# Bias by pre-filled accumulator banks, and key products on GpSimd, in the projection stage of a decoder layer

## Chip, core and metric

The kernel runs on one NeuronCore of a Trainium2 chip. The metric is device time in microseconds (us) of one execution. Names of engines in the rows: PE is TensorE (PEld its weight loads, PEq its sequencer), DVE is VectorE, ACT is ScalarE, POOL is GpSimd, SP is SyncE, which here only issues DMAs. "L602" is line 602 of the kernel before.

## What is computed

One decoder layer, on 4 x 1024 tokens of width 512 in f32: attention over a sparse set of keys, then a mixture of experts. Cut to what the change touches:

```
x = layernorm(hidden)                        # 4096 rows of 512
q = x @ Wq + bq    # 16 heads of 32           k = x @ Wk + bk    # 8 heads of 32
v = x @ Wv + bv    # 8 heads of 32
q = q * cos + rotate_half(q) * sin            # likewise k
routing = sigmoid(x @ Wr + br); idx = top_k(routing, 409)     # per batch row and head
out = softmax(where(mask(idx), q @ k.T / sqrt(32), -inf)) @ v # then @ Wo + bo, residual, experts
```

## The kernel before

Stages follow one another, with a barrier of all engines between them: `normalise_and_route` (to about 74 us of the span) lays down the normalised rows, transposed and split into a high and a low f32r part; `project_and_rank` (about 74 to 301 us) is the stage of this change; `attend` and the feed-forward part fill the rest.

`project_and_rank` walks over 32 tiles of 128 tokens. For tile n, PE makes two accumulated products: `project(n, 0)` for queries into the bank `pq[n % 2]`, and `project(n, 1)` for keys and values (256 columns each) into `pkv[n % 2]`. Each is 13 matmuls of 512 columns: one that adds the bias (a bf16 matrix `qkv_bias` whose first three rows sum to the bias, times ones, L641), then 12 for high x high, high x low and low x high over four chunks (L643 to L645). Between and behind them PE turns the rotated queries of tile n-2 (`turn`, four transposes into `pt`, L654) and subtracts their high part (`subtract_high`, L659).

The other engines each follow an order written out by hand and wait on counters:

- DVE: `multiply(n)` makes queries times cosine and sine (L505, twice) and keys times cosine and sine (L508, twice), all four read from PSUM; then some rounds of `rank` (L491, L493, L495), which pick eight largest routing values per round. 52 rounds are spread over tiles 0 to 23: three in tiles 0, 6, 12 and 18, two in the others. At tile 25 (`MERGE`) it merges two ranked halves (L528 to L540), at tile 27 it writes the row indices.
- POOL: `rotate(n)` (L602, twice: 16 query and 8 key heads in one instruction, 384 elements a row), `low_k(n-1)` (L608), and at tiles 27 to 31 the gathers of key rows for the first attention group by those indices: 3, 3, 3, 3 and 1 indirect DMAs (L136).
- ACT: `high_q(n-2)`, `high_k(n-1)`, `low_q(n-2)`, and `copy_v(n)`, which moves the values from `pkv` to the row buffer `kvrow` once tile n-2 has been stored from there.
- SP: `store(n-2)`: the high queries, the low queries, then the key and value row; at tile 24, behind `store(22)`, two small DMAs that the merge needs (`late_best`, `late_at`, L478 and L479).

The bias matrix was prepared in the stage ahead (`split_bias`, `store_rows`, `place_rows`, `zero`).

Of the kernel before, what the change touches and what calls it, by code (L numbers as in the profile page):

```python
# [37 lines left out]
class Projection:  # L38


    def __init__(self, nc, region, name, columns):
        self.nc, self.name, self.columns = nc, name, columns
        self.high = region(f"{name}_high", [P, KD, columns], F32R)
        self.low = region(f"{name}_low", [P, KD, columns], F32R)
        self.bias = region(f"{name}_bias", [P, columns], BF16)
# [3 lines left out]
    def open(self, region, name, sem):  # L49

        each = self.columns // P
        self.raw = region(f"{name}_raw", [P, KD, self.columns])
        self.whole = region(f"{name}_whole", [P, each])
        self.part = region(f"{name}_part", [P, 3, each], BF16)
        self.raw_in, self.whole_in, self.zeroed = sem(f"{name}_raw_in"), sem(f"{name}_whole_in"), sem(f"{name}_zeroed")
        self.step, self.rows_out, self.rows_in = sem(f"{name}_step"), sem(f"{name}_rows_out"), sem(f"{name}_rows_in")
        self.high_done, self.low_done = sem(f"{name}_high_done"), sem(f"{name}_low_done")

    def load(self, sp, weights, biases):

# [87 lines left out]
def normalise_and_route(nc, t, qkv, ahead, xt, cs, region, over_sixth, over_seventh):  # L148
# [3 lines left out]
    with ExitStack() as ctx:  # L152
# [10 lines left out]
        lg = region("a_lg", [HEADS, 2, HALF])  # L163
# [11 lines left out]
        ident_in, wr_zeroed, wr_in, br_in, cs_in = (sem(f"a_{n}") for n in ("ident_in", "wr_zeroed", "wr_in", "br_in", "cs_in"))  # L175
# [17 lines left out]
        def _(sp):  # L193
# [4 lines left out]
            qkv.load(sp, [t["wq"], t["wk"], t["wv"]], [t["bq"], t["bk"], t["bv"]])  # L198
            for n in range(BLOCKS):
# [10 lines left out]
                sp.dma_start(t["lg"][n // 2, :, n % 2 * HALF:(n % 2 + 1) * HALF], lg[:, n % 2]).then_inc(ahead.lg_stored, 16)  # L210
            sp.wait_ge(qkv.rows_in, 16)
# [3 lines left out]
        def _(pool):  # L215
# [7 lines left out]
            qkv.zero(nc.gpsimd)  # L223
# [6 lines left out]
        def _(dve):  # L230
# [36 lines left out]
            for n in range(BLOCKS):  # L267
# [7 lines left out]
                if n == 2:  # L275
                    qkv.split_bias(dve)

        @block.scalar
        def _(act):
# [32 lines left out]
            for n in range(BLOCKS):  # L312
# [3 lines left out]
                if n == 7:  # L316

                    act.wait_ge(qkv.low_done, KD)
                    act.wait_ge(qkv.rows_out, 16)
# [70 lines left out]
def project_and_rank(nc, t, qkv, ahead, xt, cs, region, overlay):  # L390
# [9 lines left out]
    with ExitStack() as ctx:  # L400
# [6 lines left out]
        wh, wl, bias3, ones = qkv.high, qkv.low, qkv.bias, qkv.ones  # L407
# [25 lines left out]
        q_projected, kv_projected, v_copied = sem("b_q_projected"), sem("b_kv_projected"), sem("b_v_copied")  # L433
        q_multiplied, k_multiplied, rotated = sem("b_q_multiplied"), sem("b_k_multiplied"), sem("b_rotated")
# [11 lines left out]
        def _(sp):  # L446
            def store(n):
                u = n % 2
                b, j = divmod(n, S // P)
                sp.wait_ge(qh_done, n + 1)  # L450
                sp.dma_start(t["qh"][b, :, :, j * P:(j + 1) * P].rearrange("g p c -> p g c"),
                             qh[:, u].bitcast(F32).rearrange("p (g c) -> p g c", c=P)).then_inc(q_stored[u], 16)
                sp.wait_ge(ql_done, n + 1)
                sp.dma_start(t["ql"][b, :, :, j * P:(j + 1) * P].rearrange("g p c -> p g c"),
                             ql[:, u].bitcast(F32).rearrange("p (g c) -> p g c", c=P)).then_inc(q_stored[u], 16)
                sp.wait_ge(kl_done, n + 1)
                sp.wait_ge(v_copied, n + 1)
                sp.dma_start(kv[n], kvrow[:, u]).then_inc(kv_stored[u], 16)

# [24 lines left out]
        def _(dve):  # L484
# [12 lines left out]
            def multiply(n):  # L497

                u, j = n % 2, n % (S // P)
                table = lambda part, many: cs[:, j, part:part + 1, :].broadcast_to([P, many, DH])  # L500
                dve.wait_ge(q_projected, n + 1)
                if n >= 2:
                    dve.wait_ge(rotated, 2 * n - 2)
                for part, to in enumerate((qkc, qks)):
                    nc.vector.tensor_tensor(heads(to[:, u, 0:D]), heads(pq[u][:]), table(part, HEADS), ALU.mult).then_inc(q_multiplied, 1)  # L505
# [45 lines left out]
        def _(act):  # L551
            def copy_v(n):
                u = n % 2
                act.wait_ge(k_multiplied, 2 * n + 2)
                if n >= 2:
                    act.wait_ge(kv_stored[u], 16 * (n // 2))
                nc.scalar.copy(kvrow[:, u, :, 3 * DH:], heads(pkv[u][:, D // 2:])).then_inc(v_copied, 1)

            def high_k(n):
                u = n % 2  # L560
                act.wait_ge(rotated, 2 * n + 2)
# [15 lines left out]
            nc.scalar.activation(minus[:], ident[:], ACT.Copy, scale=-1.0).then_inc(minus_set, 1)  # L577
            for n in range(TILES):
                if n >= 2:
                    high_q(n - 2)  # L580
                if n:
# [3 lines left out]
                copy_v(n)  # L585
            high_q(TILES - 2)
            low_q(TILES - 2)
            high_k(TILES - 1)
            high_q(TILES - 1)
# [3 lines left out]
        def _(pool):  # L593
            def rotate(n):
                u = n % 2
                pool.wait_ge(q_multiplied, 2 * n + 2)
                pool.wait_ge(k_multiplied, 2 * n + 2)
                if n >= 2:
                    pool.wait_ge(turned, n - 1)
                    pool.wait_ge(kl_done, n - 1)  # L600
                for a, b in ((0, DH // 2), (DH // 2, 0)):
                    nc.gpsimd.tensor_tensor(heads(rot[:, u])[:, :, a:a + DH // 2], heads(qkc[:, u])[:, :, a:a + DH // 2],  # L602
                                            heads(qks[:, u])[:, :, b:b + DH // 2], ALU.add).then_inc(rotated, 1)
# [25 lines left out]
        def _(pe):  # L629
            def project(n, part):  # L630
# [4 lines left out]
                if n >= 2:  # L635
                    if part == 0:
                        pe.wait_ge(q_multiplied, 2 * n - 2)
                    else:
                        pe.wait_ge(v_copied, n - 1)
                cols = slice(part * D, (part + 1) * D)  # L640
                nc.tensor.matmul(out[:], ones[:], bias3[:, cols], start=True, stop=False)  # L641
                for k in range(KD):
                    nc.tensor.matmul(out[:], xt.high[a][:, k, rows], wh[:, k, cols], start=False, stop=False)  # L643
                    nc.tensor.matmul(out[:], xt.high[a][:, k, rows], wl[:, k, cols], start=False, stop=False)
# [1399 lines left out]
```

## Time and profile before

| | us |
|---|---|
| median of 3 runs | 1940.16 (1936.25 to 1944.2) |
| the profiled execution, its own time | 1940.02 |
| its span in the profile | 1938.2 |
| the stage `project_and_rank` in it | 74.6 to 300.98 |
| PE busy over the whole span | 1809.4 (93%) |
| DVE, ACT, POOL busy | 1354.6, 965.3, 779.2 |

Shares over the whole span mix stages with different limits, so the stage is read by its own stretches and its order of events. A timeline row gives the start, the length, the engine and line, the operation, what is written and read, and a count, and in brackets how long the engine sat idle before it and for what. Consecutive instructions of an engine overlap a little: the distance of two starts is what one costs in a queue without waits, its length is what somebody who waits for it sees.

### The profile page before, as it was taken

The numbers are of one execution on the slowest core, as the hardware profiler recorded it, in microseconds if no ns is written. First come the engines' busy times: TensorE is split into PE (matmuls) and PEld (weight loads), VectorE is DVE, ScalarE is ACT, GpSimd is POOL, SyncE is SP. The second block draws the span as 40 slices with busy tenths as digits, with TensorE's granted clock in tenths as the row PEclk, the third lists the DMA queues.
The fourth block names the chain that finished last, engine by engine and source line by source line (L and its number), as shares of the span: only waits on it lengthen the run. The fifth ranks groups of instructions, "written<-read, shape, count | busy, mean of one in ns | idle before, by whom it ended". The sixth has DMA issues, their size and how long they took to land. (4 is left out here: it accounts for less than half of the span.)

```text
span 1938.2 us, 27972 instructions
## 1 busy us (share of the span) xinstructions
PE 1809.4 (93%) x10120; PEld 1393.1 (72%) x10149; DVE 1354.6 (70%) x2426; ACT 965.3 (50%) x1810; POOL 779.2 (40%) x652
## 2 busy tenths in 40 slices
PE   6899997999999999996996699999999999989997
PEld 5677774555555555544664699999999999989996
DVE  7699955656655566543898786777777777777774
ACT  5423323555555555652453323656556656555653
POOL 4235466666665666530000122333433433333332
PEclk8999996999999999998998899999999999999998
DMA  6144565344334433305785723788898988988884
GB/s 219 25 166 153 177 191 151 87 90 93 77 89 100 90 88 80 80 26 199 261 289 194 241 39 87 243 271 251 258 277 252 278 246 264 269 239 252 264 254 84
DMA packets 170566, 338.98 MB, mean 175 GB/s; under 512 B 23511, under 2 KB 76378, under 8 KB 160797
## 3 DMA queue, kind: packets, MB, share of 16 engines
q1 hardware_dynamic: 144124, 279.39, 45.4%
q0 software_dynamic: 25600, 57.70, 14.3%
q8 instruction: 82, 1.34, 0.3%
q14 instruction: 56, 0.45, 0.1%
q10 hardware_dynamic: 704, 0.10, 0.0%
HBM read 239.62 MB, written 95.20 MB: 173 GB/s over the span
## 5 line engine op out<-in xcount | busy, mean ns | idle before, releaser
L864 DVE TENSOR_REDUCE c_mx<-c_unit 128x2 f32<-128x832 f32 x256 | 253.1, 1021 | 211.3 <-PE c_unit L1023 210.9
L948 ACT ACTIVATE c_e<-c_ps 128x512 f32<-128x512 f32 x416 | 244.7, 602 | 238.3 <-PE c_ps L1037 210.9
L1630 DVE TENSOR_TENSOR f_w_low<-f_raw,f_w_high 128x704 fp32r<-128x704 f32 x256 | 222.4, 916 | 58.1 <-ACT f_w_high L1759 58.1
L833 POOL TENSOR_TENSOR c_es<-c_e 128x512 f32<-128x512 f32 x128 | 163.9, 1302 | 164.9 <-ACT c_e L948 164.9
L136 POOL DMA_INDIRECT ahead_rows<-kv_scratch,ahead_rowidx x208 | 199.0, 957 | 58.4 <-issue 54.9
L1597 POOL DMA_INDIRECT out<-f_y,f_row_at x64 | 116.5, 1821 | 250.9 <-DMA out<-f_y,f_row_at 115.9
L1759 ACT CAST f_w_high<-f_raw 128x704 fp32r<-128x704 f32 x256 | 185.4, 783 | 55.7 <-PE f_up L1835 55.7
L1582 POOL TENSOR_TENSOR f_xs_low<-f_xraw,f_xs_high 128x512 fp32r<-128x512 f32 x32 | 45.7, 1429 | 302.4 <-ACT f_xs_high L1751 285.3
L1779 ACT ACTIVATE f_silu<-f_up 128x352 f32<-128x352 f32 x128 | 59.4, 464 | 203.1 <-PE f_up L1835 203.1
L1635 DVE TENSOR_TENSOR f_w_low<-f_raw,f_w_high 128x512 fp32r<-128x512 f32 (+1 forms) x192 | 134.4, 720 | 21.9 <-ACT f_w_high L1767 21.7
L1835 PE MATMUL f_up<-f_sup_high,f_xs_high 128*128 128x352 f32 x512 | 129.8, 335 | 20.7 <-DVE f_sup_low L1620 15.4
L1597 POOL DMA_INDIRECT out<-f_z,f_token_at x32 | 53.2, 1663 | 182.6 <-DMA out<-f_y,f_row_at 131.5
L1835 PE MATMUL f_up<-f_sup_low,f_xs_high 128*128 128x352 f32 x512 | 125.5, 327 | 0.0
L1835 PE MATMUL f_up<-f_w_high,f_xr_high 128*128 128x352 f32 x512 | 125.5, 326 | 0.0
L1835 PE MATMUL f_up<-f_sup_high,f_xs_low 128*128 128x352 f32 x512 | 125.4, 326 | 0.0
L1767 ACT CAST f_w_high<-f_raw 128x512 fp32r<-128x512 f32 (+1 forms) x192 | 114.2, 626 | 21.2 <-PE f_py L1872 19.1
L1835 PE MATMUL f_up<-f_w_high,f_xr_low 128*128 128x352 f32 x512 | 123.8, 323 | 0.0
L1835 PE MATMUL f_up<-f_w_low,f_xr_high 128*128 128x352 f32 x512 | 123.8, 323 | 0.0
L602 POOL TENSOR_TENSOR b_rot<-b_qkc,b_qks 128x384 f32<-128x384 f32 x64 | 65.2, 1040 | 122.1 <-DVE b_qks L508 122.0
L1686 DVE TENSOR_TENSOR f_h<-f_silu,f_up 128x352 f32<-128x352 f32 x128 | 66.2, 517 | 65.9 <-ACT f_silu L1779 64.5
L1835 PEld LDWEIGHTS f_up<-f_sup_high,f_xs_high 128*128 128x128 f32 x512 | 89.3, 192 | 23.1 <-issue 21.5
L1056 PE MATMUL c_pout<-c_e,c_v 128*32 128x512 f32 x768 | 95.7, 600 | 0.0
(237 smaller groups left out, 4517.6 us busy)
## 6 DMA issues: line engine op xcount, KB each, us to landing
f_raw<-w SPq DMA_DIRECT2D x64, 1408.0 KB, 6.7
f_raw<-w SPq DMA_DIRECT2D x64, 512.0 KB, 7.3
kv_scratch<-b_kvrow SPq DMA_DIRECT2D x32, 512.0 KB, 3.2
f_raw<-w SPq DMA_DIRECT2D x64, 192.0 KB, 8.7
qh_scratch<-b_qh SPq DMA_DIRECT2D x32, 256.0 KB, 2.3
ql_scratch<-b_ql SPq DMA_DIRECT2D x32, 256.0 KB, 2.3
ahead_q<-qh_scratch SPq DMA_DIRECT2D x32, 256.0 KB, 4.3
c_q<-qh_scratch SPq DMA_DIRECT2D x32, 256.0 KB, 5.2
```

What stands on the lines that cost most here:

```text
L136: nc.gpsimd.indirect_dma_start(self.rows[:, g % 2, n], None, t["kv"][0:(g * 4 // HEADS + 1) * S * KV_HEADS], bass.IndirectOffsetOnAxis(sel ...
L833: nc.gpsimd.tensor_tensor(es[:, u, j], e[:, u, j], e[:, u, 4 + j], ALU.add).then_inc(added, 1)
L864: nc.vector.tensor_reduce(mx[:, h, 2 * m:2 * m + 2, j], unit_of("scores", g, h, p)[:, :, 0:SLOTS], AX_X, ALU.max).then_inc(s1_read, 1)
L948: nc.scalar.activation(e[:, tt % 2, n], ps[at % 2][:], ACT.Exp, scale=SCALE).then_inc(exp_done, 1)
L1056: nc.tensor.matmul(pout[head_rows(j), :], v[:, s, j * FULL + c], e[:, tt % 2, 4 * c + j], start=(c == 0), stop=False)
L1597: nc.gpsimd.indirect_dma_start(t["out"], bass.IndirectOffsetOnAxis(rows[:, what[1]:what[1] + 1], 0), source, None, compute_op=ALU.add).the ...
L1630: nc.vector.tensor_tensor(w13[1][:, at], raw13[:, r % 2, k], w13[0][:, at].bitcast(F32), ALU.subtract).then_inc(w13_low, 1)
L1635: nc.vector.tensor_tensor(w2[1][rows, at], raw2[rows, r % 2, c], w2[0][rows, at].bitcast(F32), ALU.subtract).then_inc(w2_low, 1)
L1686: nc.vector.tensor_tensor(h[:, i % 2, 0:INTER], silu[:, i % 2], up[i % 2][:, 1, 0:INTER], ALU.mult).then_inc(h_done, 1)
L1759: nc.scalar.copy(w13[0][:, chunk % RING13], raw13[:, r % 2, k]).then_inc(w13_high, 1)
L1767: nc.scalar.copy(w2[0][rows, chunk % RING2], raw2[rows, r % 2, c]).then_inc(w2_high, 1)
L1835: done = nc.tensor.matmul(up[i % 2][:, part, 0:INTER], x, w[:, cols], start=first, stop=last)
```

## The change

The bias matmuls go. The biases are loaded once, broadcast to all partitions, as f32 into a buffer `wide` (named qkv_bias). ACT copies it into each bank ahead of its 12 products (`fill_q`, `fill_kv`), which then all accumulate. Four matmuls at the start of the stage (`opened`, one per bank) write each bank once before its first fill. ACT's `copy_v` becomes `copy_kv`: it moves keys and values to `kvrow`; POOL multiplies the keys from there (`multiply_k`), and rotates queries and keys apart (`rotate_q`, `rotate_k`). SP stores the key and value row ahead of the query rows, and at the end ACT takes the last queries ahead of the last keys. In the stage ahead, the preparation of the bias matrix goes, and the routing buffer `lg` is single. The diff, cut to its core:

```diff
@@ normalise_and_route, sync
-                    qkv.store_rows(sp)
-                if n == SLOTS:
-                    qkv.place_rows(sp)
+                    at = 0
+                    for bias in (t["bq"], t["bk"], t["bv"]):
+                        sp.dma_start(wide[:, at:at + bias.shape[0]], bias.rearrange("(o n) -> o n", o=1).broadcast_to([P, bias.shape[0]])).then_inc(wide_in, 16)
+                        at += bias.shape[0]
@@ project_and_rank, sync, store(n)
-                sp.wait_ge(qh_done, n + 1)
-                sp.dma_start(t["qh"][b, :, :, j * P:(j + 1) * P].rearrange("g p c -> p g c"),
-                             qh[:, u].bitcast(F32).rearrange("p (g c) -> p g c", c=P)).then_inc(q_stored[u], 16)
-                sp.wait_ge(ql_done, n + 1)
-                sp.dma_start(t["ql"][b, :, :, j * P:(j + 1) * P].rearrange("g p c -> p g c"),
-                             ql[:, u].bitcast(F32).rearrange("p (g c) -> p g c", c=P)).then_inc(q_stored[u], 16)
                 sp.wait_ge(kl_done, n + 1)
-                sp.wait_ge(v_copied, n + 1)
+                sp.wait_ge(kv_copied, n + 1)
                 sp.dma_start(kv[n], kvrow[:, u]).then_inc(kv_stored[u], 16)
+                for name, tile, done in (("qh", qh, qh_done), ("ql", ql, ql_done)):
+                    sp.wait_ge(done, n + 1)
+                    sp.dma_start(t[name][b, :, :, j * P:(j + 1) * P].rearrange("g p c -> p g c"),
+                                 tile[:, u].bitcast(F32).rearrange("p (g c) -> p g c", c=P)).then_inc(q_stored[u], 16)
@@ vector, multiply(n)
-                dve.wait_ge(kv_projected, n + 1)
-                for part, to in enumerate((qkc, qks)):
-                    nc.vector.tensor_tensor(heads(to[:, u, D:QK]), heads(pkv[u][:, 0:D // 2]), table(part, KV_HEADS), ALU.mult).then_inc(k_multiplied, 1)
@@ scalar
+            def fill_q(n):
+                if n < 2:
+                    act.wait_ge(opened, 4)
+                else:
+                    act.wait_ge(q_multiplied, 2 * n - 2)
+                nc.scalar.copy(pq[n % 2][:], wide[:, 0:D]).then_inc(q_filled, 1)
+            def fill_kv(n):
+                if n >= 2:
+                    act.wait_ge(kv_copied, n - 1)
+                nc.scalar.copy(pkv[n % 2][:], wide[:, D:]).then_inc(kv_filled, 1)
             for n in range(TILES):
                 if n >= 2:
                     high_q(n - 2)
+                if 2 <= n + 1 < TILES:
+                    fill_q(n + 1)
+                    fill_kv(n + 1)
@@ gpsimd
             for n in range(TILES):
-                rotate(n)
+                rotate_q(n)
                 if n:
                     low_k(n - 1)
+                multiply_k(n)
+                rotate_k(n)
@@ tensor, project(n, part)
-                nc.tensor.matmul(out[:], ones[:], bias3[:, cols], start=True, stop=False)
+                pe.wait_ge(kv_filled if part else q_filled, n + 1)
+            for bank in (*pq, *pkv):
+                nc.tensor.matmul(bank[:], wh[:, 0, 0:P], wh[:, 0, 0:D], start=True, stop=True).then_inc(opened, 1)
```

POOL's queue at a tile that also gathers (tile 28), before; the numbers behind a name are partitions, heads and elements:

```order
L602 TENSOR_TENSOR b_rot<-b_qkc,b_qks 128x24x16 x2
L608 TENSOR_TENSOR b_kvrow<-b_rot,b_kvrow 128x8x32
L136 DMA ahead_rows<-kv_scratch,ahead_rowidx 128x128 x3
L602 TENSOR_TENSOR b_rot<-b_qkc,b_qks 128x24x16 x2
L608 TENSOR_TENSOR b_kvrow<-b_rot,b_kvrow 128x8x32
```

and with the change, from the same place (its lines are those of the changed kernel; L630 are the key products, L615 the rotations, L641 `low_k`, L144 the gathers):

```order
L615 TENSOR_TENSOR b_rot<-b_qkc,b_qks 128x16x16 x2
L641 TENSOR_TENSOR b_kvrow<-b_rot,b_kvrow 128x8x32
L630 TENSOR_TENSOR b_qkc<-b_kvrow,cs 128x256
L630 TENSOR_TENSOR b_qks<-b_kvrow,cs 128x256
L615 TENSOR_TENSOR b_rot<-b_qkc,b_qks 128x8x16 x2
L144 DMA ahead_rows<-kv_scratch,ahead_rowidx 128x128 x3
L615 TENSOR_TENSOR b_rot<-b_qkc,b_qks 128x16x16 x2
L641 TENSOR_TENSOR b_kvrow<-b_rot,b_kvrow 128x8x32
```

A tile on POOL has gone from three instructions to seven, and the gathers stand behind the tile's key rotation.

ACT's queue over one tile in the middle of the stage, before (L571 `high_q`, L563 `high_k`, L575 `low_q`, L557 `copy_v`):

```order
L571 CAST b_qh<-b_pt 128x512
L563 CAST b_kvrow<-b_rot 128x8x64
L575 CAST b_ql<-b_pt 128x512
L557 COPY b_kvrow<-b_pkv 128x8x32
L571 CAST b_qh<-b_pt 128x512
```

and with the change (L583 `high_q`, L557 and L562 the fills, L575 `high_k`, L587 `low_q`, L569 `copy_kv`):

```order
L583 CAST b_qh<-b_pt 128x512
L557 COPY b_pq<-qkv_bias 128x512
L562 COPY b_pkv<-qkv_bias 128x512
L575 CAST b_kvrow<-b_rot 128x8x64
L587 CAST b_ql<-b_pt 128x512
L569 COPY b_kvrow<-b_pkv 128x8x64
L583 CAST b_qh<-b_pt 128x512
```

Two fills stand behind `high_q` and ahead of `high_k`, and the last copy takes 512 columns instead of 256.

## Rows read from the trace of the kernel before

**Rows 1.** Busy us in a stretch: sum, PE, PEld, DVE, ACT, POOL; clock; DMA.
```profile
150.00:200.00 50.00, 50.00 (x232) 39.63 (x235) 48.62 (x112) 14.86 (x30) 24.82 (x24) 1.00 0.48 161
```

**Rows 2.** Timeline of PE over one tile.
```profile
121.02 0.39 PE L659 MATMUL b_pt<-b_qh,b_minus 128*128 128x512 f32 x1
...
121.25 0.39 PE L641 MATMUL b_pq<-qkv_bias,qkv_ones 128*128 128x512 bf16 x1
...
121.70 0.39 PE L644 MATMUL b_pq<-qkv_low,xt_high 128*128 128x512 f32 x1
...
127.66 0.39 PE L659 MATMUL b_pt<-b_qh,b_minus 128*128 128x512 f32 x1
```

**Rows 3.** Timeline of DVE from one tile to the next but one.
```profile
121.61 0.68 DVE L505 TENSOR_TENSOR b_qkc<-b_pq,cs 128x512 f32<-128x512 f32 x1
...
122.80 0.41 DVE L508 TENSOR_TENSOR b_qkc<-b_pkv,cs 128x256 f32<-128x256 f32 x1
...
123.46 0.68 DVE L491 MAX8 b_best<-b_lg 128x8 f32<-128x512 f32 x1
...
130.28 0.68 DVE L505 TENSOR_TENSOR b_qkc<-b_pq,cs 128x512 f32<-128x512 f32 x1
...
136.64 0.68 DVE L505 TENSOR_TENSOR b_qkc<-b_pq,cs 128x512 f32<-128x512 f32 x1
```

**Rows 4.** Groups by shape, 74 to 300 us: busy, mean ns, idle before.
```profile
L602 POOL TENSOR_TENSOR b_rot<-b_qkc,b_qks 128x384 f32<-128x384 f32 x64 | 65.2, 1040 | 122.1 <-DVE b_qks L508 122.0
L608 POOL TENSOR_TENSOR b_kvrow<-b_rot,b_kvrow 128x256 fp32r<-128x256 f32 x32 | 23.8, 745 | 2.3 <-ACT b_kvrow L563 2.3
L563 ACT CAST b_kvrow<-b_rot 128x512 fp32r<-128x512 f32 x32 | 20.0, 626 | 12.0 <-POOL b_rot L602 11.7
L508 DVE TENSOR_TENSOR b_qkc<-b_pkv,cs 128x256 f32<-128x256 f32 x32 | 13.4, 418 | 14.1 <-PE b_pkv L645 14.1
```

**Rows 5.** Timeline of PE at the start of the stage, and at tile 2.
```profile
75.41 0.63 PE L644 MATMUL b_pq<-qkv_low,xt_high 128*128 128x512 f32 x1
...
75.84 0.63 PE L645 MATMUL b_pq<-qkv_high,xt_low 128*128 128x512 f32 x1
...
77.95 0.40 PE L644 MATMUL b_pq<-qkv_low,xt_high 128*128 128x512 f32 x1
...
88.08 0.10 PEld L641 LDWEIGHTS b_pq<-qkv_bias,qkv_ones 128*128 128x128 bf16 x1 [0.26 <-issue]
```

**Rows 6.** Timeline of PE, SP and DVE around the merge.
```profile
241.57 0.39 PE L641 MATMUL b_pq<-qkv_bias,qkv_ones 128*128 128x512 bf16 x1
...
243.83 1.15 SPq L478 DMA_DIRECT2D b_late_best<-b_best  x1
...
249.50 1.04 DVE L528 TENSOR_TENSOR b_won<-b_best,b_late_best 64x409 f32<-64x409 f32 x1 [0.56 <-DMA b_late_at<-b_at]
...
254.88 0.69 DVE L505 TENSOR_TENSOR b_qkc<-b_pq,cs 128x512 f32<-128x512 f32 x1
```

**Rows 7.** Timeline of POOL, last group of three gathers and last rotation.
```profile
287.50 0.97 POOL L136 DMA_INDIRECT ahead_rows<-kv_scratch,ahead_rowidx  x1 [0.16 <-POOL b_kvrow L608]
...
290.99 1.96 POOL L602 TENSOR_TENSOR b_rot<-b_qkc,b_qks 128x384 f32<-128x384 f32 x2
```

**Rows 8.** Timeline of SP's queue: its last DMA of the stage.
```profile
299.41 0.66 SPq L458 DMA_DIRECT2D kv_scratch<-b_kvrow  x1
```

**Rows 9.** Timeline of DVE and POOL at places where both work.
```profile
123.68 1.98 POOL L602 TENSOR_TENSOR b_rot<-b_qkc,b_qks 128x384 f32<-128x384 f32 x2 [3.67 <-DVE b_qks L508]
...
28.51 0.16 DVE L251 SCALAR_TENSOR_TENSOR a_offset<-a_mv,a_rs 128x4 f32<-128x4 f32 x1
...
34.67 2.40 POOL L78 TENSOR_TENSOR qkv_low<-a_qkv_raw,qkv_high 128x1024 fp32r<-128x1024 f32 x1 [4.02 <-ACT qkv_high L73]
...
34.81 2.27 DVE L251 SCALAR_TENSOR_TENSOR a_offset<-a_mv,a_rs 128x4 f32<-128x4 f32 x1
...
276.08 2.26 POOL L136 DMA_INDIRECT ahead_rows<-kv_scratch,ahead_rowidx  x1 [0.30 <-issue]
```

More of the change, by code:

```diff
@@ L405, in sem @@
             return used[-1]
-        wh, wl, bias3, ones = qkv.high, qkv.low, qkv.bias, qkv.ones
+        wh, wl = qkv.high, qkv.low
         ident = ahead.ident
@@ L577, in _ @@
             nc.scalar.activation(minus[:], ident[:], ACT.Copy, scale=-1.0).then_inc(minus_set, 1)
+            for n in range(2):
+                fill_q(n)
+                fill_kv(n)
             for n in range(TILES):
@@ L584, in _ @@
                     low_q(n - 2)
-                copy_v(n)
+                copy_kv(n)
             high_q(TILES - 2)
             low_q(TILES - 2)
+            high_q(TILES - 1)
             high_k(TILES - 1)
-            high_q(TILES - 1)
             low_q(TILES - 1)
@@ L593, in _, with rotate, rotate_q, multiply_k @@
         def _(pool):
[L594 removed]
+            def rotate(n, cols, done):
                 u = n % 2
+                for a, b in ((0, DH // 2), (DH // 2, 0)):
+                    nc.gpsimd.tensor_tensor(heads(rot[:, u, cols])[:, :, a:a + DH // 2], heads(qkc[:, u, cols])[:, :, a:a + DH // 2],
+                                            heads(qks[:, u, cols])[:, :, b:b + DH // 2], ALU.add).then_inc(done, 1)
+            def rotate_q(n):
                 pool.wait_ge(q_multiplied, 2 * n + 2)
+                if n >= 2:
+                    pool.wait_ge(turned, n - 1)
+                rotate(n, slice(0, D), q_rotated)
+            def multiply_k(n):
+                u, j = n % 2, n % (S // P)
+                pool.wait_ge(kv_copied, n + 1)
+                if n >= 2:
+                    pool.wait_ge(k_rotated, 2 * n - 2)
+                for part, to in enumerate((qkc, qks)):
+                    nc.gpsimd.tensor_tensor(heads(to[:, u, D:QK]), kvrow[:, u, :, 2 * DH:3 * DH], cs[:, j, part:part + 1, :].broadcast_to([P, KV_HEADS, DH]), ALU.mult).then_inc(k_multiplied, 1)
+            def rotate_k(n):
                 pool.wait_ge(k_multiplied, 2 * n + 2)
                 if n >= 2:
[L599 removed]
                     pool.wait_ge(kl_done, n - 1)
[L601 to L603 removed]
+                rotate(n, slice(D, QK), k_rotated)
             def low_k(n):
@@ L634, in project @@
                 out, done = ((pq[u], q_projected), (pkv[u], kv_projected))[part]
[L635 to L639, printed above, removed]
+                pe.wait_ge(kv_filled if part else q_filled, n + 1)
                 cols = slice(part * D, (part + 1) * D)
-                nc.tensor.matmul(out[:], ones[:], bias3[:, cols], start=True, stop=False)
                 for k in range(KD):
-                    nc.tensor.matmul(out[:], xt.high[a][:, k, rows], wh[:, k, cols], start=False, stop=False)
-                    nc.tensor.matmul(out[:], xt.high[a][:, k, rows], wl[:, k, cols], start=False, stop=False)
-                    last = nc.tensor.matmul(out[:], xt.low[a][:, k, rows], wh[:, k, cols], start=False, stop=(k == KD - 1))
+                    for xk, w in ((xt.high, wh), (xt.high, wl), (xt.low, wh)):
+                        last = nc.tensor.matmul(out[:], xk[a][:, k, rows], w[:, k, cols], start=False, stop=True, skip_group_check=True)
                 last.then_inc(done, 1)
@@ L723, in attend @@
         wo.open(region, "c_wo", sem)
+        wo.open_bias(region, "c_wo", sem)
         es = sb("c_es", [P, 2, 4, HALF])
```

76 lines of the change are left out of this document (40 added, 36 removed).

## The prediction

> **What bounds the kernel now.** I first read the busy times by stretch, to see which engine fills the stage. In [rows 1] PE is busy for all of 50 us at the full clock (1.00, the 2.4 GHz level), but DVE is busy for 48.62 of them; ACT has 14.86 and POOL 24.82. So two engines stand close together, and a change on one of them alone would soon meet the other. The timelines say how close. PE's tile lasts 127.66 - 121.02 = 6.64 us [rows 2]. DVE's tile lasts 136.64 - 130.28 = 6.36 with two ranking rounds and 130.28 - 121.61 = 8.67 with three [rows 3]; over the 24 ranking tiles (20 and 4 of them) that is 161.9 / 24 = 6.75. DVE is even slightly the slower one there, and catches up after the ranking.
>
> Then I read the end of the stage, because a barrier follows and everything behind it starts there. Tile 25 starts on PE at 241.57 [rows 6], so seven tiles of 6.64 later, at about 288, its projections are through; but POOL gives out the last three gathers from 287.50 and starts the last rotation only at 290.99 [rows 7], and SP's last DMA stands at 299.41 [rows 8]; the next stage begins at 300.98. So in the last tiles POOL is the queue that ends last: a gather tile costs it 3.49 us for three gathers [rows 7] and about 2.8 for its arithmetic (two of 1.04 and one of 0.745 [rows 4]), 6.3 against PE's 6.64, and two held-up spells tip it over.
>
> **The change part by part.** The sum is made on the stage's own clock, and against the profiled execution's 1940.02, which is within 0.01% of the median 1940.16.
>
> *Bias products.* Two products last from 121.25 to 121.70 [rows 2], 0.225 each; a tile loses two, so PE's tile goes from 6.64 to 6.19. The fills that replace them are two ACT copies of 512 columns. The trace has none from SBUF to PSUM; the nearest is L563 with 0.626 [rows 4]. Between 0.3 and 1.2 (half and twice that) it makes no difference: ACT's tile goes from 14.86 / 50 x 6.64 = 2.0 us [rows 1] to 3.6 of 6.19 (two fills, and 256 more columns in the last copy). A fill stands right behind `high_q`, which can run when PE has done 12 products (2.8) and the four transposes (0.4); with 0.6 for each of the two the query fill ends at 4.4 of the tile ahead of the one that needs it, 1.8 us early. If that cover goes, PE waits for each fill, and turns and copies fall late behind it.
>
> *Start.* Now PE needs four opening matmuls and a fill. At the start its products run at half their pace: starts 0.43 apart, length 0.63; from 77.95 on lengths are 0.40 [rows 5]. Opening costs 3 x 0.43 + 0.63 = 1.9, fill and handover 0.75, less the 0.43 of the bias: 2.2 late. If the pace still rises at the same time, six of the products that were slow run fast, 6 x 0.2 = 1.2, and 1.0 is left. I take the middle, 1.6. Three more bias products are gone by tile 2, which started at 88.08 [rows 5]: 88.08 + 1.6 - 0.7 = 89.0.
>
> *Key products leave DVE.* They take 123.46 - 122.80 = 0.66 a tile [rows 3], so the tiles become 5.70 and 8.01, 6.09 on average, against PE's 6.19. DVE stays out of the way, by 0.1 a tile only.
>
> *Key products come to POOL, the rotation is split.* From 384 to 256 elements the length falls from 1.04 to 0.745 [rows 4], 0.295 for 128. So two query rotations (256 elements) cost 1.45, two key rotations (128) 0.85, `low_k` 0.73; a key product (256, heads strided, the tables repeated) is not in the trace, and lies between 0.418, what DVE takes for it, and 1.04, what POOL takes for half as much more; I take 0.74 by `low_k`, which has its size and its strides. That gives 4.5 a tile against 2.8. In the middle of the stage this is hidden in PE's 6.19. For the price of that product a rule bears on it: the Trainium skill, GPSIMD Engine Reference, Engine selection, says to do elementwise work on VectorE, since GpSimd is about two times slower on two inputs. By that the product would be an estimated 2 x 0.418 = 0.84, and twelve of them in the last tiles would add 1.2 us to the sum below.
>
> *The end, where it counts.* Tile 25 starts at 89.0 + 23 x 6.19 = 231.4 (241.57 before). The two DMAs for the merge follow the store of tile 22, 2.3 later (243.83 - 241.57), and the merge starts 5.7 behind that (249.50) and lasts 5.4 (to 254.88) [rows 6]: 239.4 to 244.8. I add 1.0, because POOL now works beside it (below): 245.8. Then come DVE's products of tile 26 (1.3), and POOL starts that tile at 247.1, later than PE is ready for it. From there POOL has no pause: six tiles x 4.5 = 27.0; four times three gathers at 3.49 and one more, 15.1; `low_k` of tile 31, 0.7; and 2.6 for two gathers or rotations held up while DVE copies the key picks, as the gather of 2.26 [rows 9] instead of 0.97 [rows 7]. That is 292.5. SP then gives out the row and both query rows (1.3), and the barrier takes 0.9, as from 299.41 + 0.66 to 300.98 [rows 8]: 294.7 for 300.98, a gain of 6.3. PE's projections would be through by 275 (89.0 + 30 x 6.19), and it waits: of some 13 us that PE saves, POOL's gather tiles (8 us each against 6.19) keep half.
>
> *Moved and nothing else.* The row stored ahead lets `copy_kv` go earlier; `low_k` decides it, and SP is not behind. The last keys behind the last queries: 0.6 of ACT, beside POOL's gathers. In the stage ahead, splitting the bias took DVE under 1 us, which lay beside ACT's copies that the next DVE step waits for anyway; the broadcast loads come at a time when the DMA queues have room; `lg` single adds a wait only for the second block, whose store is long done. Together 0; if they were not hidden, 1 us either way. The next stage starts with its own waits on DVE and POOL, as before.
>
> **DVE beside POOL.** A four-element DVE instruction with two SBUF inputs takes 0.16 alone and 2.27 when POOL's L78 runs, until that ends [rows 9]. The ranking is not touched: L491 takes 0.68 at 123.46 [rows 3] although POOL's rotation starts at 123.68 [rows 9]. The merge has such instructions, hence the 1.0 (bounds 0 and 2.4, POOL's work in that time). [...]
>
> **Rivals.**
> 1. *POOL is cheaper than I think.* Key products at 0.6 instead of 0.74 (-1.7), no waits at the merge (-1.0), one hold-up less (-1.3), a start of 1.0 (-0.6): 290.1, and 1929; with all hold-ups gone 1927.5. A whole gain (PE through at 275, 7 us for the last turns: 282.5, 1921.5) needs 2.7 a tile on POOL beside the gathers, which the rows of POOL exclude. For it: POOL's instructions overlap a little in its queue. 0.27.
> 2. *POOL is dearer:* key products at 1.04 (+3.6), gathers held up more, or the fills late once in a while: 1937 to 1945, no change. For it: that operand pattern was never run here. 0.13.
> 3. *DVE takes the bound back, and it is slower.* Its slack is 0.1 a tile. If POOL's key products held up the ranking as L78 held up L251, 0.74 a product, then 1.4 x 24 tiles, some 33 us, would come on top: 1967. It is slower than before from 0.37 a tile on, and by over 0.5% from 0.8. Against it stands the 0.68 above. 0.07.
>
> **How the numbers follow.** Forecast (0.53): the stage ends at about 294.7, 1940.0 - 6.3 = 1933.7, say 1933.5, with 1930.5 to 1937 for itself. The range for all cases takes in the start (1.0 to 2.2), the merge, the key product between 0.6 and 1.04: 1927 to 1941. Half a per cent (9.7 us) is about what a measurement of this kernel can tell from no change: 1930.5 and below is faster, to which rival 1 gives nearly all of its chance: 0.27. Slower by as much: rival 3, 0.07. The rest, 0.66, is no change that can be told.
>
> **What would show it.** PE's tile at 6.2 with no bias products; DVE's two-round tile at 5.7; POOL's seven instructions at 4.5 together; tile 25 at 231; POOL without a pause from 247 to 292, PE waiting several us for the last rotations; the next stage at 294.7. Wrong if PE waits for fills in the middle of the stage, if ranking instructions grow beyond 0.7, if the key product is far from 0.74, or if the next stage begins with a wait for the gathers, which now end only some 4 us ahead of it.

## The result, and the profile after

The changed kernel takes 1930.65 us (median of ten runs, 1924.79 to 1939.41) against 1942.57 for the kernel before in ten runs beside it: a ratio of 0.9944, with a 95% interval from 0.9928 to 0.9961. It is faster by 0.56%, 10.9 us (7.6 to 14.0). Forecast were 1933.5 us, a gain of 6.3, and no change that can be told. The time lies in the range; the gain is larger than forecast, and the interval leaves no room for no change.

The profiled execution of the changed kernel happens to be its slowest (1939.41), so the total of that trace shows nothing. Its stage does: it begins with a matmul at 74.68 (74.62 before), and the next stage begins at 293.69 (300.98 before, behind [rows 8]): 7.3 us sooner.

First the busy times by stretch, as in [rows 1] (us in the stretch, then PE, weight loads, DVE, ACT, POOL, the granted clock, the DMA share, GB/s):

```profile
150.00:200.00 50.00, 50.00 (x237) 41.37 (x236) 48.41 (x107) 26.59 (x51) 39.60 (x57) 1.00 0.52 171
...
250.00:300.00 50.00, 33.39 (x149) 25.83 (x147) 10.68 (x17) 17.51 (x36) 41.12 (x60) 0.83 0.59 173
```

The last stretch in the kernel before:

```profile
250.00:300.00 50.00, 41.56 (x190) 32.30 (x192) 20.87 (x41) 14.85 (x30) 34.17 (x35) 0.93 0.61 192
```

PE is still never idle in the middle, and DVE still close behind; POOL went from 24.82 to 39.60 of 50. In the last stretch PE had 42 of 50 and POOL 34; now PE has 33 and POOL 41 (6.3 us of that stretch already belong to the next stage): the order of the two has turned. The groups by shape between 100 and 225 give the prices that the prediction had to bound (busy us, mean ns, idle ahead):

```profile
L630 POOL TENSOR_TENSOR b_qks<-b_kvrow,cs 128x256 f32<-128x256 f32 x21 | 15.5, 740 | 0.0
...
L495 DVE MAX8 b_best<-b_lg 128x8 f32<-128x512 f32 x45 | 31.0, 690 | 0.8
...
L557 ACT COPY b_pq<-qkv_bias 128x512 f32<-128x512 f32 x21 | 12.5, 597 | 0.0
```

A key product costs POOL 0.74, a fill costs ACT 0.60, and the ranking's 0.69 did not grow (0.691 for the same instruction before). DVE's first product of the queries marks its tiles (start, length):

```profile
101.85 0.68 DVE L508 TENSOR_TENSOR b_qkc<-b_pq,cs 128x512 f32<-128x512 f32 x1
...
107.55 0.68 DVE L508 TENSOR_TENSOR b_qkc<-b_pq,cs 128x512 f32<-128x512 f32 x1
...
118.96 0.68 DVE L508 TENSOR_TENSOR b_qkc<-b_pq,cs 128x512 f32<-128x512 f32 x1
...
126.98 0.68 DVE L508 TENSOR_TENSOR b_qkc<-b_pq,cs 128x512 f32<-128x512 f32 x1
```

5.70 with two rounds, 8.02 with three: the forecast (5.70 and 8.01), for 6.36 and 8.67 in [rows 3]. The start on PE, which answers to [rows 5]:

```profile
74.68 1.15 PE L691 MATMUL b_pq<-qkv_high 128*128 128x512 f32 x2 [2.16 <-PEq L1961]
75.63 1.05 PE L691 MATMUL b_pkv<-qkv_high 128*128 128x512 f32 x2
77.37 0.80 PE L674 MATMUL b_pq<-qkv_high,xt_high 128*128 128x512 f32 x1 [0.68 <-ACT b_pq L557]
...
80.95 0.63 PE L674 MATMUL b_pq<-qkv_high,xt_low 128*128 128x512 f32 x1
81.37 0.48 PE L674 MATMUL b_pq<-qkv_high,xt_high 128*128 128x512 f32 x1
```

The opening lasts to 76.68, the fill costs a pause of 0.68, and the slow products of 0.63 last until 81.37, where those of before had ended at 77.95. The end of the stage, which answers to [rows 6 to 8], on PE, DVE, POOL and SP:

```profile
231.65 0.39 PE L674 MATMUL b_pq<-qkv_high,xt_high 128*128 128x512 f32 x1
```

```profile
237.96 0.58 DVE L528 TENSOR_TENSOR b_won<-b_best,b_late_best 64x409 f32<-64x409 f32 x1 [2.10 <-DMA b_late_at<-b_at]
...
242.46 0.68 DVE L508 TENSOR_TENSOR b_qkc<-b_pq,cs 128x512 f32<-128x512 f32 x1
```

```profile
243.81 1.42 POOL L615 TENSOR_TENSOR b_rot<-b_qkc,b_qks 128x256 f32<-128x256 f32 x2 [0.87 <-DVE b_qks L508]
...
248.83 1.43 POOL L615 TENSOR_TENSOR b_rot<-b_qkc,b_qks 128x256 f32<-128x256 f32 x2 [0.55 <-DVE b_qks L508]
...
252.05 0.73 POOL L630 TENSOR_TENSOR b_qkc<-b_kvrow,cs 128x256 f32<-128x256 f32 x1 [1.09 <-ACT b_kvrow L569]
...
254.60 1.96 POOL L144 DMA_INDIRECT ahead_rows<-kv_scratch,ahead_rowidx  x1 [0.17 <-issue]
...
261.20 2.04 POOL L630 TENSOR_TENSOR b_qkc<-b_kvrow,cs 128x256 f32<-128x256 f32 x1
...
290.23 0.73 POOL L641 TENSOR_TENSOR b_kvrow<-b_rot,b_kvrow 128x256 fp32r<-128x256 f32 x1
```

```profile
291.85 0.90 SPq L461 DMA_DIRECT2D ql_scratch<-b_ql  x1
293.69 0.32 SPq L140 DMA_DIRECT2D c_q<-qh_scratch  x1
```

Tile 25 starts at 231.65, 9.9 us sooner than before; PE's tiles are (231.65 - 90.33) / 23 = 6.14 long. The merge runs from 237.96 to 242.46. From the first gather on POOL's instructions stand end to end, with 0.3 between gathers, until 290.96. PE's waits in the stage from 100 on (total, times, longest) are two pairs, both in the last tiles:

```profile
PE b_pt L688 <- ACT b_qh L583: 5.1, 2, 4.4
PE b_pt L683 <- POOL b_rot L615: 4.6, 2, 2.5
```

### The profile page after: what moved, and what is told of

Same layout as the page of the kernel before. It is cut to its first block and busy times, and to the rows that moved or that the text cites. A ratio compares the mean times of both kernels' runs of the same rounds, so it can differ in the third digit from the quotient of the medians.

```text
span 1937.6 us, 28016 instructions
## 1 busy us (share of the span) xinstructions
PE 1800.3 (93%) x10077; PEld 1391.2 (72%) x10089; DVE 1327.1 (68%) x2357; ACT 1004.5 (52%) x1874; POOL 833.6 (43%) x778
## 5 line engine op out<-in xcount | busy, mean ns | idle before, releaser
L144 POOL DMA_INDIRECT ahead_rows<-kv_scratch,ahead_rowidx x208 | 198.6, 955 | 58.4 <-issue 55.3
L1800 ACT CAST f_w_high<-f_raw 128x512 fp32r<-128x512 f32 (+1 forms) x192 | 114.1, 626 | 24.3 <-PE f_py L1905 18.4
L615 POOL TENSOR_TENSOR b_rot<-b_qkc,b_qks 128x128 f32<-128x128 f32 (+1 forms) x128 | 74.0, 600 | 56.2 <-DVE b_qks L508 53.5
```

Of the source, the lines that this page charges most:

```text
L144: nc.gpsimd.indirect_dma_start(self.rows[:, g % 2, n], None, t["kv"][0:(g * 4 // HEADS + 1) * S * KV_HEADS], bass.IndirectOffsetOnAxis(sel ...
L615: nc.gpsimd.tensor_tensor(heads(rot[:, u, cols])[:, :, a:a + DH // 2], heads(qkc[:, u, cols])[:, :, a:a + DH // 2], heads(qks[:, u, cols]) ...
L1800: nc.scalar.copy(w2[0][rows, chunk % RING2], raw2[rows, r % 2, c]).then_inc(w2_high, 1)
```

## The experiments

Of each edit the core is shown; `...` stands for operands left out, and waits that only keep the order are left out too.

**Theory:** the two halves of the change need each other. Without the key products DVE leaves PE free to run at its own pace; without bias products that pace is 6.14. What is gained up to tile 25 is then partly given back, because POOL, now with 1.5 us of key products a tile, sets the end. **Rivals:** the gain is PE's alone and DVE was no bound; the end hangs on the merge, the gathers and SP, whatever POOL multiplies; POOL's work beside the ranking costs DVE.

All times in this table are from the stage's first matmul of the same profiled execution: the stage ahead ends up to 2.7 us apart from one execution to the next (73.82 to 76.52). Tile 2 and tile 25 are their first projections on PE, the last column is the next stage's first DMA. Each row is a single execution; how far they agree is seen at tile 2, where the six kernels that start as the changed one does lie between 15.55 and 15.69. Numbers 4 to 7, 9 and 10 were timed once, so only their stage is read.

| kernel | first matmul at | tile 2 | tile 25 | next stage |
|---|---|---|---|---|
| before | 74.62 | 13.50 | 166.95 | 226.36 |
| changed | 74.68 | 15.65 | 156.97 | 219.01 |
| 1 bias alone | 76.49 | 15.67 | 169.04 | 225.33 |
| 2 keys alone | 76.52 | 13.54 | 166.06 | 229.74 |
| 3 late keys on VectorE | 74.58 | 15.69 | 157.01 | 212.30 |
| 4 late keys twice | 74.92 | 15.55 | 156.85 | 226.43 |
| 5 middle keys twice | 75.58 | 15.67 | 156.98 | 219.03 |
| 6 fill each bank | 75.06 | 12.17 | 153.48 | 215.54 |
| 7 casts on ScalarE | 74.88 | 15.63 | 156.94 | 216.94 |
| 8 three edits | 75.06 | 12.16 | 153.46 | 206.75 |
| 9 no pause | 74.91 | 14.05 | 155.36 | 217.48 |
| 10 number 6 again | 73.82 | 13.47 | 154.78 | 216.92 |

**1. Bias alone.** The key products back on DVE; `copy_kv` becomes the copy of values alone, behind them, and one rotation takes queries and keys:

```
 multiply(n), DVE:
+    dve.wait_ge(kv_projected, n + 1)
+    for part, to in enumerate((qkc, qks)):
+        nc.vector.tensor_tensor(heads(to[:, u, D:QK]), heads(pkv[u][:, 0:D // 2]), ...).then_inc(k_multiplied, 1)
 copy_kv(n), ACT:
-    act.wait_ge(kv_projected, n + 1)
+    act.wait_ge(k_multiplied, 2 * n + 2)
 GpSimd:
-    multiply_k(n), rotate_k(n)
```

> The changed kernel with one part undone: VectorE multiplies the keys again, out of the bank, and GpSimd rotates queries and keys in one piece; the fills stay and the bias products stay away. Theory (DVE stands close behind PE, so the bias edit alone meets it): DVE's tiles are 6.36 and 8.67 again, 6.75 on average over the 24 ranking tiles, against PE's 6.19, so PE waits for DVE in the middle of the stage (through the fills) and tile 25 starts on PE at 239 to 242 us, as before (241.57) or little ahead. Behind the ranking PE gains 0.45 a tile, and POOL needs 6.3 for a gather tile: the next stage begins at 298 to 301, 0 to 3 us ahead of before. Rival (DVE was no bound, the gain is PE's alone): tile 25 at 231 to 233, and the next stage at 285 to 290, since POOL's tail is short again.

Measured: ratio 0.999 (0.9968 to 1.0012), which can't be told from no change; the stage is 1.0 us shorter than before. Tile 25 comes at 245.53, beyond the 239 to 242 given, though that stage began 1.9 us late: from its first matmul it takes 2.1 more than before, which is the start's price. Two tile starts and the wait between them on PE, and the one ACT copy that it goes back to:

```profile
129.59 0.50 PE L663 MATMUL b_pq<-qkv_high,xt_high 128*128 128x512 f32 x1
...
137.78 0.50 PE L677 MATMUL b_pt<-b_qh,b_minus 128*128 128x512 f32 x1 [1.96 <-ACT b_qh L586]
138.27 0.79 PE L663 MATMUL b_pq<-qkv_high,xt_high 128*128 128x512 f32 x1
```

```profile
136.87 0.37 ACT L572 COPY b_kvrow<-b_pkv 128x256 f32<-128x256 f32 x1 [5.45 <-DVE b_qks L511]
137.14 0.59 ACT L586 CAST b_qh<-b_pt 128x512 fp32r<-128x512 f32 x1
```

PE's tile is 8.68 long here, DVE's three-round tile to the hundredth (8.68, from 126.21 to 134.89 by its first products). ACT waits 5.45 us for DVE's key product, which stands behind three ranking rounds; its cast of the queries stands behind that wait, and PE waits for the cast. From tile 2 to tile 25 PE's mean tile is 6.67, as before (6.67), and not 6.14. So DVE sets PE's pace, through ACT, and the rival (285 to 290) falls.

**2. Keys alone.** The kernel before, with GpSimd's key products, the split rotation, ScalarE's copy of keys and values and the new order of stores; the bias products stay:

```
 multiply(n), DVE:
-    two tensor_tensor over the keys
 GpSimd:
-    rotate(n); low_k(n - 1)
+    rotate_q(n); low_k(n - 1); multiply_k(n); rotate_k(n)
```

> The kernel before with the other part alone: GpSimd multiplies the keys and rotates them apart, ScalarE copies keys and values, the stores are in the changed order; the bias products stay. Theory (PE sets the middle, POOL sets the end): PE's tile stays 6.64 and tile 25 starts at 241 to 242; from there to the next stage POOL needs what it needs in the changed kernel, 293.7 - 231.5 = 62.2 us, so the next stage begins at about 303.7, 2.7 us later than before, and the whole is 0.1 to 0.2 per cent slower. Rival (POOL's extra work hides in the waits of the last tiles): the next stage at 299 to 301. Second rival (the merge and the gathers go by a fixed chain behind tile 24): 300 to 302.

Measured: ratio 1.0022 (1.0004 to 1.004), slower; the stage is 3.4 us longer than before (2.7 forecast). From tile 25 to the next stage it takes 63.7, the changed kernel 62.0; 1.3 of the difference are PE's slower tiles up to the first gather (24.3 us behind tile 25 for 23.0), the rest lies behind it.

So one half gives 1.0 us, the other costs 3.4, and the two together give 7.3.

**3 and 4. Late keys on VectorE; late keys twice.** In tiles 26 to 31 the key products go to DVE, which has nothing to rank there; or GpSimd does each of them a second time:

```
 number 3: multiply(n), DVE:
+    if n >= MERGE + 1:
+        dve.wait_ge(kv_projected, n + 1)
+        for part, to in enumerate((qkc, qks)):
+            nc.vector.tensor_tensor(heads(to[:, u, D:QK]), heads(pkv[u][:, 0:D // 2]), ...).then_inc(k_by_vector, 1)
 and copy_kv(n) waits for k_by_vector from there on
 number 4: multiply_k(n), GpSimd:
+    if MERGE + 1 <= n:
+        the same two tensor_tensor ahead of them, then_inc(k_again, 1)
```

> The changed kernel, but in tiles 26 to 31, behind the merge, VectorE multiplies the keys out of the bank, as it did before. Theory (POOL's 1.5 us of key products a tile are what keeps half of PE's gain): POOL has 12 products of 0.74 less, 8.9 us; a gather tile costs it 3.0 + 3.5 = 6.5 against PE's 6.19, so the next stage begins at 284.5 to 287 (293.7 in the changed kernel), and the whole is some 7 to 9 us below the changed kernel, 1921 to 1924. Rival (the end hangs on the merge, the gathers and SP, not on the key products): next stage at 291 to 294. Second rival (DVE is held up beside POOL's gathers, and POOL waits for DVE instead): 288 to 291.

> The changed kernel with a second, identical pair of key products on GpSimd in tiles 26 to 31 (12 products of 0.74). Theory (POOL has no pause from the merge on): the next stage begins 8.5 to 9.5 us later, at 302 to 303. Rival (the products lie beside waits): 293.7 to 297.

Measured: number 3 ends the stage at 286.88, 6.7 us sooner than the changed kernel, and takes 0.9928 of the kernel before (0.9899 to 0.9958); number 4 ends it 7.4 later. Both have the sign and nearly the size forecast (number 3 ends where forecast, but its 1925.1 us lie above the 1921 to 1924 given; number 4 was given 8.5 to 9.5), so the rival with a fixed chain falls. Products in a row start 0.69 apart on POOL, not 0.74: twelve are 8.3. Of these number 4 hides 0.8 in a wait for ACT ahead of tile 27's products, which shrinks from 1.09 to 0.27, and 0.55 in the wait ahead of tile 27's rotation, which goes; two rotations held up beside DVE's copies cost it 0.6 more than the two hold-ups of the changed kernel. Number 3 loses 0.9 ahead of the first gather (252.77 for 254.60), where POOL then waits for DVE, and 0.9 from POOL's last instruction to the next stage, 0.5 of them on SP's last DMA (1.38 for 0.90). One tile of number 3 on POOL:

```profile
265.32 1.43 POOL L624 TENSOR_TENSOR b_rot<-b_qkc,b_qks 128x256 f32<-128x256 f32 x2
...
268.43 0.97 POOL L144 DMA_INDIRECT ahead_rows<-kv_scratch,ahead_rowidx  x1 [0.16 <-issue]
...
271.91 1.43 POOL L624 TENSOR_TENSOR b_rot<-b_qkc,b_qks 128x256 f32<-128x256 f32 x2
```

6.59 with gathers, against 8.1 in the changed kernel (from 268.54 to 276.66 there) and 6.14 on PE: POOL is still the longer of the two.

**5. Middle keys twice.** The second pair in tiles 2 to 23 (`2 <= n` and `n < MERGE - 1` in place of the condition of number 4):

> The changed kernel with a second, identical pair of key products on GpSimd in tiles 2 to 23, beside the ranking (44 products of 0.74). Theory (POOL has room in the middle and does not touch the ranking): POOL's tile goes from 4.5 to 6.0 us, still under PE's 6.15, the ranking instructions stay at 0.68 to 0.69 us, tile 25 starts 156.5 to 158 us behind the stage's first matmul (157.0 in the changed kernel) and the next stage begins at most 1 us later. Rival (VectorE is held up by GpSimd's work): ranking instructions above 0.75, and tile 25 later by 10 us and more.

The stage takes 219.03 (219.01), tile 25 comes at 156.98 (156.97). POOL's is the fifth of the busy times:

```profile
150.00:200.00 50.00, 50.00 (x237) 41.33 (x236) 48.43 (x106) 25.73 (x50) 49.37 (x73) 1.00 0.50 162
```

```profile
L495 DVE MAX8 b_best<-b_lg 128x8 f32<-128x512 f32 x45 | 31.1, 690 | 0.8
```

POOL is full, 49.37 of 50, and neither PE nor the ranking (690 ns again) notices. The third rival falls: the ranking doesn't slow down, even beside a POOL with no room left.

**7. Casts on ScalarE.** The two copies of the key picks, in tiles 28 and 29:

```
-    nc.vector.tensor_copy(ahead.kt[KeysAhead.MAXROW:P, s], pick_rows[KeysAhead.MAXROW:P])
+    nc.scalar.copy(ahead.kt[KeysAhead.MAXROW:P, n - MERGE - 3], pick_rows[KeysAhead.MAXROW:P])
```

> The changed kernel with the two copies of the key picks (32 x 2560, in tiles 28 and 29) on ScalarE instead of VectorE. Theory (VectorE's copies hold GpSimd's gather or product beside them): the two long ones, a gather of 1.96 and a product of 2.04, fall back to 0.97 and 0.73, and the next stage begins 2.0 to 2.4 us sooner, at 291.3 to 291.7 (293.7 in the changed kernel). Rival (a copy of this shape holds GpSimd from whichever engine): the same two hold-ups stay, 293.5 to 294.5.

```profile
254.78 1.20 POOL L144 DMA_INDIRECT ahead_rows<-kv_scratch,ahead_rowidx  x1 [0.17 <-issue]
...
258.52 1.45 POOL L613 TENSOR_TENSOR b_rot<-b_qkc,b_qks 128x256 f32<-128x256 f32 x2
259.91 0.74 POOL L639 TENSOR_TENSOR b_kvrow<-b_rot,b_kvrow 128x256 fp32r<-128x256 f32 x1
260.61 0.73 POOL L628 TENSOR_TENSOR b_qkc<-b_kvrow,cs 128x256 f32<-128x256 f32 x1
```

```profile
258.31 2.34 ACT L601 CAST ahead_kt<-b_pick_rows 32x2560 fp32r<-32x2560 f32 x1
```

The stage is 2.1 us shorter: the product of 2.04 is back at 0.73, the gather of 1.96 at 1.20. On ScalarE the copy takes 2.34, from 258.31 to 260.65, and the POOL instructions beside it have their usual length. The Trainium skill, SBUF — State Buffer, Who interferes with whom, names copies and casts of VectorE among the instructions that can keep GpSimd out for their whole length, and says that ScalarE waits for nobody. The runs agree: 1.3 and 0.8 us for the two hold-ups beside VectorE, and 2.33 and 2.34 us for the two copies on ScalarE, whatever POOL does beside them. The prediction had priced them at 2.6 together, from [rows 7, 9].

**6, 9 and 10. The start.** Each bank's fill behind its own opening (6, and 10 once more); or the opening as it is, with two matmuls more behind it (9):

```
 6: -    act.wait_ge(opened, 4)                    +    act.wait_ge(opened, 2 * n + 1)      fill_q, n < 2
                                                   +    act.wait_ge(opened, 2 * n + 2)      fill_kv, n < 2
    -    for bank in (*pq, *pkv):                  +    for bank in (pq[0], pkv[0], pq[1], pkv[1]):
 9: -    for bank in (*pq, *pkv):                  +    for bank in (*pq, *pkv, pkv[1], pkv[1]):
                                                   +    act.wait_ge(opened, 6)              fill_kv, n == 1
```

> The changed kernel with one thing different at the start: each bank's first fill waits for its own opening matmul alone, and the banks are opened in the order in which they are needed, so that ScalarE fills the first bank while PE opens the others. The changed kernel takes 15.6 us from the stage's first matmul to tile 2 (13.5 in the kernel before); its products stay at 0.63 until 4.0 us behind PE's pause of 0.68 us, those of before until 3.4 us behind the start. Theory A (the pause counts: PE's slow pace starts anew behind it): without a pause the pace rises 3.4 to 4 us behind the first opening matmul, and tile 2 starts at 13.2 to 13.8. Theory B (the slow pace has nothing to do with the pause, only the fill and the hand-over are saved): 0.7 less, 14.7 to 15.0. The end of the stage, which POOL sets behind the merge, moves by as much as tile 25 does.

> The changed kernel with two opening matmuls more, of the fourth bank again, so that PE is at work while ScalarE fills the first bank; the first fill still waits for the first four. In the changed kernel the granted clock falls to 0.50 just behind the first opening matmul and stays there for 6.6 us, across PE's pause of 0.68; in the kernel before it stays for 3.3. Theory A (the pause prolongs the low stretch): it ends after 3.3 us, and tile 2 starts 14.0 to 14.5 us behind the first matmul (15.6 in the changed kernel). Theory B (the opening itself does it, not the pause): the stretch is 6.6 long again, tile 2 at 15.5 to 16.0.

> The kernel with each bank's fill behind its own opening matmul, run once more. In its first run, and in the kernel with three edits, the granted clock did not fall at all at the start of the stage, where it fell in all runs with the other openings. If that follows from the edit: no fall again, tile 2 at 12.1 to 12.3 us behind the first matmul. If it was the chance of where the stage began: a fall of 3.3 us, and tile 2 at 13.2 to 14.0. In either case the next stage begins by the same amount sooner than in the changed kernel (219.0 us behind the stage's first matmul).

The granted clock, by microsecond, is the last figure but two. Of the changed kernel:

```profile
74.00:75.00 1.00, 0.32 (x1) 0.35 (x2) 0.00 (x0) 0.31 (x1) 0.00 (x0) 0.86 0.15 33
...
80.00:81.00 1.00, 1.00 (x4) 0.71 (x3) 0.00 (x0) 0.00 (x0) 0.00 (x0) 0.50 0.00 0
81.00:82.00 1.00, 1.00 (x5) 0.82 (x4) 0.00 (x0) 0.00 (x0) 0.00 (x0) 0.73 0.00 0
```

Of number 9:

```profile
75.00:76.00 1.00, 1.00 (x5) 0.78 (x6) 0.00 (x0) 0.20 (x1) 0.00 (x0) 0.92 0.00 0
...
79.00:80.00 1.00, 1.00 (x5) 0.77 (x5) 0.00 (x0) 0.00 (x0) 0.00 (x0) 0.88 0.00 0
```

Of number 6, and then of number 10:

```profile
75.00:76.00 1.00, 0.94 (x4) 0.67 (x4) 0.00 (x0) 0.75 (x2) 0.00 (x0) 1.00 0.00 0
```

```profile
74.00:75.00 1.00, 1.00 (x3) 0.75 (x3) 0.00 (x0) 0.70 (x3) 0.00 (x0) 0.53 0.00 0
...
77.00:78.00 1.00, 1.00 (x5) 0.77 (x5) 0.00 (x0) 0.00 (x0) 0.00 (x0) 0.76 0.01 0
```

Since there are two levels, 1.00 and 0.50 (2.4 and 1.2 GHz), the mean of a microsecond says where in it the clock changed: 0.86 puts the fall at 74.72, and 0.73 the rise at 81.54. So the changed kernel's low stretch lasts 6.8 us; that of number 9, where PE does not pause, from 75.84 to 79.24, 3.4, and that of number 10 from 74.06 to 77.48, 3.4 as well. In number 9 tile 2 comes at 14.05 for 15.65, although the first fill still waits for the same four matmuls. So it is the pause of 0.68 that keeps the low stretch on. The other executions divide the same way: 6.8 us in numbers 1, 3, 4, 5 and 7, which have the pause, and 3.4 in the kernel before and in number 2, which have none. Number 6 had no fall at all, which neither of its theories had foreseen; its repeat had one, and tile 2 at 13.47 as forecast for that case. So the edit alone does not spare a start the fall. Whether it makes that likelier is not shown: two of the three starts with it (6 and 8) escaped, and none of the nine others. The 2.2 us of number 10 are what the edit gives with the fall, and 1.3 more come when the fall stays out.

**8. Three edits together:** numbers 3, 6 and 7.

> The changed kernel with three edits together: key products of tiles 26 to 31 on VectorE, the fill of each bank behind its own opening matmul, the copies of the key picks on ScalarE. With the key products of the late tiles on VectorE alone the stage took 212.3 us (219.0 in the changed kernel, 226.4 before), and GpSimd's gather tiles took 6.6 against PE's 6.15. Theory (the terms add, until PE's own end binds): 2 us from the start and 2 from the copies, so the stage takes 208 to 209.5 us, and the whole some 17 us less than before, ratio 0.989 to 0.993. Rival (the copies on ScalarE come into the way of its fills and casts, or hold GpSimd all the same): 210 to 211.5, and PE waiting for fills in tiles 28 to 30.

Measured: 1921.65 us, 0.9887 of the kernel before (0.9863 to 0.9911). The stage takes 206.75, 19.6 us less than before; it is below the 208 given, and the clock did not fall in this execution either, which number 6 against number 10 puts at 1.4 us of the stage. POOL's tile with gathers is 6.60 (from 266.73 to 273.33), and from the first gather on POOL's instructions stand end to end, so POOL still sets the end. But PE no longer waits for POOL's rotations, and only 2.2 us for ACT's casts of the last queries (in the changed kernel 4.6 for rotations and 5.1 for casts):

```profile
PE b_pt L701 <- ACT b_qh L588: 2.2, 2, 1.3
```

## Why the prediction was right, and where it was off

*Bias products and fills.* Right: PE's tile is 6.14 (6.19 forecast, 1.05 us over 23 tiles), and PE waits for no fill behind the start.

*Key products leave DVE.* Right to 0.01 us a tile; number 1 shows that this slack is what the bias edit needs. The rows of PE alone (never idle before) would have hidden it.

*Key products on POOL.* 0.74 was right. The estimate by the rule of the Trainium skill, GPSIMD Engine Reference, Engine selection, was 0.84; the measured ratio to DVE's 0.418 [rows 4] is 1.77.

*Start.* Mis-sized: tile 2 came at 90.33 for 89.0, a price of 2.9 where 1.6 stood and 2.2 was the upper bound. The step that failed is when the pace rises: the lower bound had it "at the same time" as before, the upper one 2.2 later; the slow products ended 3.4 later (81.37 for 77.95), because the pause prolongs the low stretch (number 9).

*Merge.* Mis-sized the other way: it begins 6.3 behind tile 25 where 8.0 stood, and lasts 4.5 where 6.4 stood. DVE's rows of the merge, before and then changed (L528 before is in [rows 6], 1.04):

```profile
250.47 1.18 DVE L529 CAST b_early_key<-b_at 64x409 f32<-64x409 uint32 x1
251.57 0.89 DVE L530 TENSOR_SCALAR b_late_key<-b_late_at 64x409 f32<-64x409 uint32 x1
...
253.72 0.58 DVE L536 TENSOR_TENSOR b_early_key<-b_early_key,b_late_key 64x409 f32<-64x409 f32 x1
```

```profile
238.46 0.36 DVE L529 CAST b_early_key<-b_at 64x409 f32<-64x409 uint32 x1
238.74 0.36 DVE L530 TENSOR_SCALAR b_late_key<-b_late_at 64x409 f32<-64x409 uint32 x1
...
240.36 1.01 DVE L536 TENSOR_TENSOR b_early_key<-b_early_key,b_late_key 64x409 f32<-64x409 f32 x1
241.40 0.79 DVE L538 TENSOR_SCALAR b_keyf<-b_early_key,b_base 64x409 f32<-64x409 f32 x1
```

The 1.0 for POOL's work beside it was there: L536 and the two instructions behind it are 0.9 longer than before. What failed is the 5.4 taken as a merge without POOL: its first three instructions had run beside POOL's rotation and `low_k` and were 1.8 longer than they are now, so the 1.0 was added to a time that already held such a cost. It begins 1.7 sooner because the second of its DMAs, issued 3.6 behind tile 25 (3.5 before), lands 2.6 behind its issue, for 4.4 before; why it lands sooner stays open. So POOL starts tile 26 at 243.81, 3.3 before the forecast 247.1: the merge won 3.6 and PE's pace 1.05, the start lost 1.3.

*The end.* Right in kind: POOL sets it, and numbers 3 and 4 show it from both sides. "POOL has no pause" was wrong until 252: 1.8 us of waits (0.55, 1.09 and 0.17), so 47.15 for 45.4; from its last instruction to the next stage 2.7 for 2.2. Sum: -3.3 + 1.8 + 0.5 = -1.0, the next stage at 293.69 for 294.7. That the end came within 1.0 is in part luck: the start, the merge and POOL's waits were each off by 1.3 to 3.6, and the errors cancelled.

*Moved and nothing else; the next stage.* Right: the stage ahead ended as before, and the next one began as before, 7.3 sooner. Its last c_psm product is only 5.9 sooner (875.44 for 881.34), but from the stage's first DMA to there it takes between 579.4 and 581.8 in the twelve profiled executions, so the 1.4 between can't be told from chance.

*Rivals and chances.* Of the first the outcome came, faster by over half a per cent, which stood at 0.27, but not by its terms: key products at 0.74, hold-ups still 2.1, the merge held up by 0.9, a start of 2.9. No change that can be told, at 0.66, did not come; half a per cent was too coarse a bound, since ten runs of each kernel gave an interval of 0.17% to either side. The second and third fell, the third by number 5.

*What stays open.* The stage accounts for 7.3 of the 10.9 us measured (7.6 to 14.0), and the forecast of 6.3 for the whole lies below that interval. The feed-forward behind it takes from 857.0 to 868.6 us from its first matmul to the end in the twelve profiled executions (860.1 before, 865.7 changed, and both ends of that spread in kernels that don't touch it), so single traces can't tell whether a part of the rest is real. Numbers 1, 3 and 8 have the changed kernel's code outside this stage; there the whole gains 1.9, 14.0 and 22.0 us by the ratios, and the stage 1.0, 14.1 and 19.6, which lie inside the intervals. Nothing there points to a gain elsewhere, but intervals of 4 to 6 us to either side do not exclude it.

## What to carry to other kernels

Where two engines stand within a few per cent of each other, relieve both or none: here, in the stage, one half gave 1.0 us, the other cost 3.4, and together they gave 7.3. Ask of work moved to an idle engine in which tiles that engine is idle: POOL took a second pair of products in the middle for nothing, and paid for the first pair in the last six tiles, where DVE had become the idle one. When a stage starts with a hand-over, keep TensorE at work through it (1.6 us here, by number 9).

## What the runs showed of the hardware that was not expected

A pause of PE of 0.68 us behind the fall of the granted clock kept it at 0.50 for 6.8 us in six executions, against 3.4 in the four that fell without a pause. In two of twelve starts with 2.2 us of idle time ahead the clock did not fall at all, both with each bank filled behind its own opening. A one-input copy of 32 x 2560 on VectorE held a gather and a product of GpSimd by 0.8 and 1.3 us; from ScalarE it held nothing. In the merge both ran longer beside each other: a sum of VectorE with two inputs in SBUF took 1.01 us for 0.58, and GpSimd's products 1.10 and 1.07 for 0.74. Two-input products on GpSimd and on VectorE out of PSUM, or the ranking, ran side by side at full length.
